# Attention maxima from 32-row stacks built on chip, 1024 keys per instruction, with double-buffered score stacks and later bulk transfers

**Trace summary.** One profiled execution on the slowest core, in us unless ns is written; L12 is line 12 of the kernel. 1 busy time (PEld: TensorE's weight loads), 2 busy tenths in 40 slices (PEclk: granted clock), 3 DMA queues, 4 the chain that ended last, 5 costly groups with the idle time before them and its releaser, 6 DMA issues. The chain is left out here.

```text
span 1196.1 us, 12397 instructions; the slowest of 8 cores (1181.5 to 1196.1 us)
## 1 busy us (share of the span) xinstructions
PE 1016.5 (85%) x3970; PEld 416.4 (35%) x3970; DVE 697.9 (58%) x1157; ACT 485.5 (41%) x848; POOL 251.8 (21%) x402
## 2 busy tenths in 40 slices
PE   7956667898999999999983759999998546999994
PEld 4312223563333444344451112333332232344431
DVE  5789998683333334333334728888893364666623
ACT  4564344304224333433332126666667231145451
POOL 0147663500000000000000113233321011533321
PEclk8988999888888999999996559999999888899997
DMA  5313220407000000000016920000000257300000
GB/s 110 75 42 110 70 82 7 124 1 246 4 0 1 0 1 1 0 1 1 0 28 159 167 57 6 6 6 6 6 6 5 70 131 198 134 1 6 6 5 16
DMA packets 23177, 56.63 MB, mean 47 GB/s; under 512 B 8753, under 2 KB 11434, under 8 KB 20834
## 3 DMA queue, kind: packets, MB, share of 16 engines
q1 hardware_dynamic: 21576, 55.68, 17.8%
q0 software_dynamic: 1536, 0.16, 0.1%
HBM read 50.86 MB, written 3.23 MB: 45 GB/s over the span
## 5 line engine op out<-in xcount | busy, mean ns | idle before, releaser
L2394 DVE TENSOR_REDUCE a_mx<-a_ring 128x1 f32<-128x512 f32 x352 | 218.6, 659 | 71.8 <-PE a_ring L2300 56.2
L2360 ACT ACTIVATE a_prob<-a_score 128x512 f32<-128x512 f32 (+3 forms) x384 | 184.6, 548 | 119.5 <-PE a_score L2317 79.7
L1366 DVE TENSOR_TENSOR f_hid<-f_pw,f_sg 128x512 f32<-128x512 f32 x160 | 106.9, 688 | 207.7 <-PE f_pw L1214 106.2
L1307 ACT ACTIVATE f_sg<-f_pg 128x512 f32<-128x512 f32 x162 | 96.3, 597 | 200.1 <-PE f_pg L1254 200.0
L2300 PE MATMUL a_ring<-e_kst,e_qst 72*128 72x512 bf16 x352 | 139.5, 408 | 31.6 <-DMA e_qst<-scratch2q 19.1
L2317 PE MATMUL a_score<-e_qst,e_kst 75*128 75x512 bf16 (+3 forms) x384 | 132.7, 361 | 25.1 <-DMA e_qst<-a_mrow 19.7
L1223 PE MATMUL f_acc<-f_hid,f_late 128*128 128x512 f32 x216 | 114.7, 615 | 0.2 <-DVE f_hid L1366 0.2
L1254 PE MATMUL f_pg<-xn,f_late 128*128 128x512 f32 x216 | 112.8, 604 | 1.9 <-ACT f_sg L1307 1.9
L2334 PE MATMUL a_acc<-a_prob,vst 128*32 128x512 f32 (+3 forms) x768 | 93.8, 561 | 0.0
L1856 POOL MEMSET vst<- 128x2048 f32 x2 | 3.6, 1804 | 418.6 <-POOLq L64 418.6
L1761 POOL TENSOR_TENSOR e_hid<-e_prod,wide 128x512 f32<-128x512 f32 x48 | 60.9, 1270 | 122.8 <-DVE e_prod L1740 93.2
(11 more groups left out here) (348 smaller groups left out, 1307.8 us busy)
## 6 DMA issues: line engine op xcount, KB each, us to landing
ms_c_sb<-c_table SPq DMA_DIRECT2D x16, 512.0 KB, 4.3
e_w<-in_e_w SPq DMA_DIRECT2D x10, 768.0 KB, 11.0
f_late<-in_e_w SPq DMA_DIRECT2D x6, 1152.0 KB, 13.7
wide<-table SPq DMA_DIRECT2D x24, 256.0 KB, 14.7
e_early<-in_e_w SPq DMA_DIRECT2D x3, 1152.0 KB, 10.3
e_kst<-scratch2k SPq DMA_DIRECT2D x36, 64.0 KB
e_qst<-scratch2q SPq DMA_DIRECT2D x12, 192.0 KB
e_kst<-scratch3k SPq DMA_DIRECT2D x36, 64.0 KB
```

The costliest lines, as they stand in the source:

```text
L1307: act.activation(sg[:, k % BUF, :], pg[:, k % 2, :], ACT.Silu).then_inc(sg_ready, 1)
L1366: dve.tensor_tensor(hid[:, k % BUF, :], pw[:, r % QUAD, :], sg[:, k % BUF, :], ALU.mult).then_inc(hid_ready, 1)
L2360: act.activation(prob[:, g % 2, hh, lows[g]:CH], score[:, n % NSC, 0:CH - lows[g]], ACT.Exp, scale=scale).then_inc(prob_ready, 1)
L2394: dve.tensor_reduce(mx[:, hh, qt, half:half + 1], slot[:, 0:k1 - k0], AX.X, ALU.max).then_inc(ring.emptied, 1)
```

**Starting point.**

| what | before |
|---|---|
| time, median of 3 runs (lowest to highest) | 1205.56 us (1198.82 to 1207.04) |
| the profiled execution: own time, span of its slowest core | 1197.85 us, 1196.1 us |
| TensorE, VectorE, ScalarE, GpSimd busy over the span | 1016.5, 697.9, 485.5, 251.8 us |
| stretch of layer 2's attention from first search to last sum | about 652 to 936 us |
| same in layer 3 | about 988 to 1177 us |

**Task.**

```python
# layer 2                                            # layer 3
xd = (x @ W_down).reshape(b, t, 16, 8)               # q, k = gelu(rotated projections), 16 heads of 8
keys = einsum('bthk,hik->bthi', xd, tokeys) * scale  # scores = einsum('bhqd,bhkd->bhqk', q, k) * scale
queries = einsum(..., toqueries) * scale             # scores = where(causal, -inf, scores)
dot = einsum('bqhs,bkhs->bhqk', queries, keys)       # attn = softmax(scores)
attn = softmax(dot, axis=-1)                         # out = einsum('bhqk,bhkd->bhqd', attn, v)
out = einsum('bhqk,bkhs->bqhs', attn, values) @ W_unify + b_unify
```

**Change tried.** Each head's maxima are searched with a stack of 32 rows (two parts of the queries times two parts of the keys, times 8) in place of 72 rows. These stacks are not read back from DRAM: selection matmuls (2 for a block of 512 queries, 4 for one of keys) build them from the parts in PSUM, and ScalarE or VectorE copies them out. A quarter of them (6 of 24 in layer 2, 4 of 16 in layer 3) are built in the projection stage, the others in the lead, one after each step of the search. Two heads share the 128 rows; the two halves of the keys stand in different groups of 32 rows, so the two matmuls of a search step use different rows. A search step covers up to 1024 keys, in a slot of two PSUM banks, with one reduction; the reduction over the halves goes. The ring has two such slots (a gate and an up product of an expert share one), and the scores have two banks where they had three. The score stacks are held for two passes and loaded anew for each. The SyncE queue sends the router's table and the first half of its spread first, then two parts of expert weights, then waits for the maxima of the first four heads, then loads the next stacks; the rest follows pass by pass. The causal mask of layer 3 is loaded with the weights.

```diff
-    def __init__(self, ps, sem, size, entries):
-        self.banks, self.size = ps("ring", [P, size, CH]), size
+    def __init__(self, ps, sem, size, slots):
+        self.banks, self.size = ps("ring", [P, size, 2 * CH]), size
         self.filled, self.emptied = sem("ring_filled"), sem("ring_emptied")
-        self.at = {e: i for i, e in enumerate(entries)}
+        entries = [(e, i, j) for i, slot in enumerate(slots) for j, e in enumerate(slot)]
+        self.at = {e: n for n, (e, _, _) in enumerate(entries)}
+        self.place = {e: (i, j) for e, i, j in entries}
+        self.last = [self.at[slot[-1]] for slot in slots]
+
+    def slot(self, entry):
+        return self.banks[:, self.place[entry][0] % self.size, :]
 
     def bank(self, entry):
-        return self.banks[:, self.at[entry] % self.size, :]
+        i, j = self.place[entry]
+        return self.banks[:, i % self.size, j * CH:(j + 1) * CH]
 
     def wait_free(self, pe, entry):
-        if self.at[entry] >= self.size:
-            pe.wait_ge(self.emptied, self.at[entry] - self.size + 1)
+        i, j = self.place[entry]
+        if j == 0 and i >= self.size:
+            pe.wait_ge(self.emptied, self.last[i - self.size] + 1)
...
     def __init__(self, io, sb, sem, scratch, queries):
         self.io, self.scratch, self.queries = io, scratch, queries
-        self.k = sb("kst", [ROWS + NPART, NH, L], BF16)
-        self.q = sb("qst", [ROWS + NPART, NH, queries], BF16)
-        self.loaded = [sem(f"stacks{hg}") for hg in range(NH // GH)]
+        self.k = sb("kst", [ROWS + NPART, 2, GH, L], BF16)
+        self.q = sb("qst", [ROWS + NPART, 2, GH, CH], BF16)
+        self.loaded = [sem(f"stacks{b}") for b in range(2)]
...
+    def wait(self, eng, it):
+        eng.wait_ge(self.loaded[it % 2], self.count * (it // 2 + 1))
...
+class Finders:
+
+
+    SLICES = 4
+
+    def __init__(self, io, sb, sem, queries):
+        self.io = io
+        self.prob = sb("prob", [P, 2, GH, CH])
+        self.parts = [self.prob[:, j, :, :].rearrange("p h t -> p (h t)").bitcast(BF16)[:, 0:NPART * n]
+                      .rearrange("p (a t) -> p a t", a=NPART) for j, n in enumerate((queries, L))]
+        self.q, self.k = sb("fq", [P, NH // 2, queries], BF16), sb("fk", [P, NH // 2, CH], BF16)
+        self.sel = sb("fsel", [P, 2, 6, P], BF16)
+        self.sel_in, self.mm = sem("fsel_in"), sem("stack_mm")
+        self.by_scalar, self.by_vector = sem("stack_by_scalar"), sem("stack_by_vector")
...
+        self.chunks = queries // CH
+        self.entries = [(g, j, c) for g in range(NH // 2) for j, n in ((0, self.chunks), (1, 1)) for c in range(n)]
+        self.first = len(self.entries) // 4
+        self.scalar_first = -(-self.first // 2)
+
+    def sync_load(self, sp):
+        load(sp, self.sel_in, [(self.sel[:, :, :, :], self.io["find_sel"])])
+
+    def product(self, pe, i, bank):
+
+        g, j, c = self.entries[i]
+        rows, odd = slice(32 * (g // 2), 32 * (g // 2) + 32), g % 2
+        if j == 0:
+            terms = [(a, a, c) for a in range(2)]
+        else:
+            terms = [(2 + 2 * k + a, a, k) for k in range(2) for a in range(2)]
+        for n, (kind, a, k) in enumerate(terms):
+            mm = pe.matmul(bank, self.sel[rows, odd, kind, :], self.parts[j][rows, a, k * CH:(k + 1) * CH],
+                           start=(n == 0), stop=(n == len(terms) - 1))
+        mm.then_inc(self.mm, 1)
+
+    def target(self, i):
+        g, j, c = self.entries[i]
+        return self.q[:, g, c * CH:(c + 1) * CH] if j == 0 else self.k[:, g, :]
...
+    def tensor_first(self, pe, banks):
+
+        pe.wait_ge(self.sel_in, 16)
+        for i in range(self.first):
+            if i >= self.SLICES:
+                pe.wait_ge(self.by_vector if i % 2 else self.by_scalar, (i - self.SLICES) // 2 + 1)
+            self.product(pe, i, banks[i % self.SLICES])
...
+    def scalar_some(self, act, banks):
+        for i in range(0, self.first, 2):
+            act.wait_ge(self.mm, i + 1)
+            act.activation(self.target(i), banks[i % self.SLICES], ACT.Copy).then_inc(self.by_scalar, 1)
+
+    def vector_some(self, dve, banks):
+        for i in range(1, self.first, 2):
+            dve.wait_ge(self.mm, i + 1)
+            dve.tensor_copy(self.target(i), banks[i % self.SLICES]).then_inc(self.by_vector, 1)
...
+    def tensor_late(self, pe, i, banks):
+        if i - self.first >= 2:
+            pe.wait_ge(self.by_scalar, self.taken(i - 2))
+        self.product(pe, i, banks[:, (i - self.first) % 2, :])
+
+    def scalar_late(self, act, i, banks):
+        act.wait_ge(self.mm, i + 1)
+        act.activation(self.target(i), banks[:, (i - self.first) % 2, :], ACT.Copy).then_inc(self.by_scalar, 1)
...
-        split = Split(sb, sem, scratch, (L, L), [router.wide[:, 3 + j, :] for j in range(2)])
+        split = Split(sem, scratch, (L, L), [router.wide[:, 3 + j, :] for j in range(2)], finders.parts)
...
+                pe.wait_ge(qk_ready, 2)
+                for j in range(2):
+                    pe.wait_ge(split.hi[j], 1)
+                    pe.wait_ge(split.mid[j], 1)
+                finders.tensor_first(pe, slices)
...
+                finders.scalar_some(act, slices)
...
                 for j in range(2):
                     split.vector_rest(dve, j, feat[:, j, :])
+                finders.vector_some(dve, slices)
                 for j in range(2):
                     split.vector_lo(dve, j)
...
-LAST_PAUSE = 4
+LAST_PAUSE = 2
 LEAD_ROWS = 2
 WEIGH_LAG = 3
-
-
-LEAD_PLAIN = (4, 1, 20)
+TURN = 2
+
+
+LEAD_PLAIN = (4, 1, 14)
...
-            if n > 0 and i == min(lead_slot, len(tiles) - 1):
+            if n > 0 and i == TURN:
...
             if found == LEAD_ROWS:
                 order.append(("rows",))
+            if late_stacks:
+                order.append(("stack", late_stacks.pop(0)))
             if lead_start <= found <= lead and found % lead_slot == 0:
...
+    assert not late_stacks
...
-    tiles = []
-    for qt in range(QC):
-        for half in range(2):
-            end = min((half + 1) * CH, (qt + 1) * STEP if causal else L)
-            if end > half * CH:
-                tiles.append((qt, half, half * CH, end))
+    tiles = [(qt, (qt + 1) * STEP if causal else L) for qt in range(QC)]
     lows = [kt // HALVES * P if causal else 0 for kt in range(KT)]
-    RING, NSC = 3, 3
+    RING, NSC = 2, 2
...
-                if causal:
-                    load(sp, mask_in, [(mask[:, :, :], io["mask"])])
+                router.sync_store(sp)
+                router.spread(sp, 0)
+                side.load(sp, EARLY_PARTS, min(EARLY_PARTS + 2, PARTS))
+                sp.wait_ge(mrow_in[GH - 1], 16)
                 stacks.load(sp, 1)
-                router.sync_store(sp)
-                for hg in range(2, NG):
-                    stacks.load(sp, hg)
-                router.spread(sp)
-                side.load(sp, EARLY_PARTS, len(side.w_in))
-                for e in order:
-                    if e[0] == "sum" and e[2] == KT - 1:
-                        store(e[1])
+                side.load(sp, EARLY_PARTS + 2, min(EARLY_PARTS + 4, PARTS))
+                for it in range(NPASS):
+                    store(it)
+                    if it + 2 < NPASS:
+                        stacks.load(sp, it + 2)
+                    if it == 0:
+                        for c in range(1, chunks):
+                            router.spread(sp, c)
+                    side.load(sp, EARLY_PARTS + 4 + 2 * it, min(EARLY_PARTS + 6 + 2 * it, PARTS))
...
-                    qt, half, k0, k1 = tile
+                    qt, end = tile
                     qc, h = head_of(n)
-                    if tile == tiles[0] and qc == 0 and h % GH == 0:
-                        pe.wait_ge(stacks.loaded[h // GH], stacks.count)
+                    g, odd = divmod(h, 2)
+                    if tile == tiles[0] and qc == 0:
+                        finders.wait_group(pe, g)
                     q0 = qc * CH + qt * P
-                    mm = pe.matmul(slot[:, 0:k1 - k0], qst[0:ROWS, h, q0:q0 + P], kst[0:ROWS, h, k0:k1],
-                                   start=True, stop=True)
-                    edge = qt * STEP
-                    if causal and k0 <= edge < k1:
-                        mm = pe.matmul(slot[:, edge - k0:edge - k0 + STEP], identb[:, :], mask[:, 0:HALVES, :],
+                    for k0 in range(0, end, CH):
+                        row = 64 * odd + 32 * (k0 // CH)
+                        mm = pe.matmul(slot[:, k0:min(k0 + CH, end)], finders.q[row:row + 32, g, q0:q0 + P],
+                                       finders.k[row:row + 32, g, 0:min(CH, end - k0)], start=True, stop=True)
+                    if causal:
+                        edge = qt * STEP
+                        mm = pe.matmul(slot[:, edge:edge + STEP], identb[:, :], mask[:, 0:HALVES, :],
                                        start=False, stop=True, skip_group_check=True)
```

(108 more changed lines are left out.)

68 lines of the change are left out of this document (34 added, 34 removed).

**Effect.** Run time went up by 2.7%.

The changed kernel takes 1235.55 us against 1202.19 us of before (medians of 4 runs each): 1.0271 times as long, interval 1.0187 to 1.0354. All ratios here leave out the executions in which the cores of one die had a lower clock than the others, so that a ratio can differ from that of the medians beside it.

A forecast was written before the change was run, and what follows sets the result against it. TensorE was taken as the bound in the attention of layers 2 and 3. The terms 14 + 3 + 12 + 2 = 31 us off 1205.6 gave 1175 us, 8 times in 10 between 1150 and 1203.

The forecast's parts named there:

- The wait of 17.55 us for the first maxima goes, count 14: Ahead of the search: the 17.55 us DMA wait goes, but the spread still runs ahead of the maxima, so 14 us counted.
- The wait for the stacks of layer 2 brings nothing: Ahead of the search: the 19.05 us DMA wait counts as nothing, as the projection ends later by about as much.
- A reduction of 1024 keys takes about 1222 ns: VectorE's search reductions: about 1222 ns where two took 1364, 0.14 us saved a pair, 15 us over 108.
- Two search matmuls on different rows run side by side, and half of their net time goes, 24 us: TensorE's search matmuls in layer 2's steady passes: if two run side by side, about 24 us goes over all passes.
- Net gain in the passes of layer 2, 12 us: Layer 2's passes: 12 us counted, as VectorE can't follow wholly and ScalarE often waits for a score with two banks.
- the strongest way to the other side: Two score banks: each exponential waits for its matmul, 0.3 to 0.5 us more in 96 groups, 40 us; time 1215 us.
- Layer 3 gains 3 us at its start and 2 in its passes: Layer 3: mask wait of 9.54 us shrinks, 3 counted with the smaller spread wait; 2 in passes, where experts fill TensorE.

**Why the prediction was wrong.**

The change was forecast to save 31 us (1175 us) and cost 33 (1235.55). **The main cause is the PSUM banks:** search slots of 1024 keys take four of the eight, and the scores have two where they had three, so TensorE waits for ScalarE to empty one. With the third score bank taken away alone, the old kernel's passes (first to last sum of values) grew by 18 us in layer 2 and by 6.5 in layer 3 at full clock. The whole kernel was 1.0259 times as long as before, against 1.0271 for the whole change; on the two cores at full clock in layer 3 the bank alone added 26 us to the 561 from layer 2's projection on. With the old banks, the old search steps and the old expert places given back to the changed kernel on 128 rows, it fell from 1223.91 to 1192.73 us.

- *The wait of 17.55 us for the first maxima goes, count 14.* Right. The lead of layer 2 (first search to first sum) fell from 50.0 to 37.5 us, and to 32.3 where the search and selection matmuls used all 128 rows. A part of it is one expert step that now comes after the first score.
- *The wait for the stacks of layer 2 brings nothing.* Right: the projection up to the first search took 24.4 us both times.
- *A reduction of 1024 keys takes about 1222 ns.* Right, 1221. But the search matmuls stood idle before their start for 1.0 us in 220 (gaps over 0.15 us), so VectorE's gain or loss mattered little.
- *Two search matmuls on different rows run side by side, and half of their net time goes, 24 us.* The half is right, the rest is missing. The second starts 0.003 us after the first and saves 0.216. But going from a full matmul to a 32-row one and back adds 0.10 us each way (0.32 us from start to start where 0.22 was), 0.20 a step. With all 128 rows, without switches and with nothing side by side, the passes of layer 2 took 250.4 us against 249.3. With steps of 512 keys, where every matmul switches and nothing is saved, they took 259.3 against 222.6 on full rows. The Trainium skill ("TensorEngine Tiling (Array Packing)", "Key Properties") says that changing the tiling mode drains TensorE. The longer distances here fit that, at 0.10 us a change.
- *Net gain in the passes of layer 2, 12 us.* This is the step that failed. They grew by 23 us. The sum let two score banks only trim the gain ("ScalarE often waits for a score") and kept their price, 0.3 to 0.5 us in each of 96 groups of four exponentials, for the strongest way to the other side, where slower had a chance of 0.07 in all. Measured alone: 18 us over 64 groups of layer 2, 0.28 a group, and 6.5 us over 32 groups of layer 3 at full clock, 0.20 a group. The side case was the case, and its 1215 us was still 21 short of what came. Two things misled. TensorE was called the bound by the 0.3 us that its search matmuls waited, and the scores were not looked at. And the idle time of ScalarE, 73 us in 220, was read as room; but TensorE takes its matmuls in the one fixed order of events, so it has nothing else to do while it waits for a bank. In the changed kernel two scores in a row start 0.489 us apart in place of 0.226, and with half as many search steps to stand between them such pairs are 91 a core, where they were 27. The other 5 of the 23 us were not run by themselves; one expert step more in these passes is among them.
- *Layer 3 gains 3 us at its start and 2 in its passes.* Failed as well: +2.1 us in the projection, +2.2 in the lead, +24.3 in the passes. The prediction did not count the expert steps. A head now has four search steps where it had six, so the lead holds fewer slots for experts: 8 of the 34 steps lie ahead of the first score where 11 did. With two of them put back, the passes shrank by 8.4 us and the lead grew by 7.8; at that rate the three make 12.6 us of the 24.3, an estimate. The score bank makes 6.5. The lead should have been shorter by the work it lost, and it was, 51.0 us where it had been 62.0, once the rows were full; on 32 rows it was 64.2.
- *Nothing was said of the clock.* The leads run on 32-row matmuls for most of their time, and the granted clock was 0.50 in layer 2's (1.2 GHz throughout), where it had been 0.56, and 0.73 in layer 3's, where it had been 0.89. With the same instructions on 128 rows it was 0.93 and 0.95, and the leads were 5.2 and 13.2 us shorter. "TensorE: Matmul & The Clock Gate" of the Trainium skill says in Part 1 that activity releases the throttle. Here TensorE was busy 34.40 of 37.50 us of the lead at 0.50, and 27.32 of 31.70 at 0.94, so the lead with the larger busy share had the lower clock; what had been changed were the rows in use.

How the parts add up: the changed kernel is 42 us behind from layer 2's projection on (561 to 603, medians of the cores; 33 us in the times of the slowest core). Of these, 22 go with full rows (603 to 581), 18 of them in the two leads. Another 29 go with the old banks, slots and expert places (581 to 552), or 39 where only cores at full clock in layer 3 are compared (581 to 542). That leaves a kernel 9 us ahead of before, or 20 at full clock. The share of the two double slots, apart from the score banks, was not run by itself, nor was the third score bank given back to the changed kernel alone: +18 us of the +23 in layer 2's passes is what the score bank cost in the old kernel.

**What to carry to other kernels.**

An instruction that takes more PSUM takes it from a queue that is already in use: count the banks, and price the queue that shrinks by the distance of its starts, not by the idle share of its consumer. Ask also what the order will be: work that is taken out from between two fills of such a queue was what hid the wait. Alternating one search step on row groups with full matmuls gave back 0.20 us for 0.216 saved; by these numbers (an estimate, no run shows it) row groups pay only where several such steps stand in a row. Where operations are placed by counting search steps, fewer steps move other work too.

**What the runs showed of the hardware.**

- 32-row matmuls kept the granted clock at 0.50 for the whole lead of 37.5 us, at 92% busy; the same matmuls with 128 rows had 0.93.
- A core can have a granted clock of 0.81 for about 160 us in one execution and not in another, with the same code. In one profile of the changed kernel core 0 had it from 217 to 377 us and core 5 did not (0.98):

```profile
217.00:377.00 160.00, 152.07 (x685) 71.48 (x684) 78.16 (x121) 47.38 (x71) 12.28 (x13) 0.81 0.22 67
217.00:377.00 160.00, 146.97 (x732) 70.15 (x731) 84.89 (x130) 53.39 (x81) 14.05 (x14) 0.98 0.21 70
```

- Such a stretch costs about 20 us. The code ahead of layer 2, unchanged, took 607 to 612 us (clock 0.94 to 0.96) on the cores without it and 627 to 632 us (0.89 to 0.93) on those with it, in all seven profiles. Where it fell into layer 3, with the old banks and 128 rows, the passes took 137.4 to 137.6 us (clock 0.90) on four cores and 126.1 on the four others of the same execution.
- The slowest core of eight had the early stretch in all seven profiles, and in three of them a second one in layer 3, so a stage table by core is needed to see differences below 20 us.
